# DLRM tower, one core: lookups run whole, row transposes in pairs, and one of a lookup's eight one-hots made by ScalarE

## Chip, core and metric

One core of a Trainium2 chip runs the whole program. The metric is the device time of one execution in microseconds, the median over runs. The core has five engines that run their own instruction streams in order and meet at semaphores: TensorE (PE in the profile, its weight loads PEld), VectorE (DVE), ScalarE (ACT), GpSimd (POOL) and SyncE (SP), which here only issues transfers.

## What is computed

2048 samples have 128 dense features and 26 ids, one for each of 26 embedding tables of width 128. The 27 vectors of a sample (dense features first) are multiplied with each other, the 351 products of different vectors are set behind the dense features, the dense features are added once more, and three layers follow. Cut to what matters:

```
e = stack([tbl_f[ids[:, f]] for f in range(26)], axis=1)
combined = concatenate([dense[:, None, :], e], axis=1)
inter = einsum('bfd,bgd->bfg', combined, combined)[:, iu, ju]   # 351 pairs
h = concatenate([dense, inter, dense], axis=1)
h = maximum(h @ W_top1 + b_top1, 0)      # 607 -> 512
h = maximum(h @ W_top2 + b_top2, 0)      # 512 -> 256
y = h @ W_top3                           # 256 -> 1
```

## The kernel before

The 2048 samples are 16 tiles of 128, in five blocks of 2, 4, 4, 4 and 2 tiles (blocks 0 to 4). A block's embeddings come in two ways. Eleven tables of 1000 rows (nine in blocks 0 and 4) are **looked up** on TensorE: a table lies in SBUF in eight chunks of 128 rows, as a high and a low part, and for each chunk VectorE makes a one-hot matrix (128 rows by the block's 512 or 256 samples), by comparing the ids with the row numbers (`hots`, L580). TensorE multiplies it with both parts (`look`, L400 and L401), 16 matmuls into one PSUM bank, and ScalarE copies the bank to `emb` (`look_out`, L496). There are eight one-hot buffers, and one-hot n uses buffer n % 8, so the last of every lookup uses the last buffer. A lookup is issued in two halves of four chunks, with step names `("look", k, 0)` and `("look", k, 1)`. The lookups are numbered through: 0 to 8 are block 0's, 9 to 19 block 1's, 20 to 30 block 2's, 31 to 41 block 3's and 42 to 50 block 4's. The ids of a lookup are loaded by SP, broadcast to 128 partitions, into one of three buffers (`lids`, L331). They are padded to a multiple of three, so a one-hot of 512 samples is 513 wide.

The other vectors are **gathered** by GpSimd, 128 rows a transfer (L377), into seven row slots of four vectors each; the dense rows come by SP (`drow`, L338). A group of three or four is transposed by TensorE (`embed`, L411) and copied to `emb` by ScalarE (L508, and L505 for the dense ones). GpSimd starts a block's gathers, from block 2 on, when the last gram of the block before is done.

When a block's vectors are in place, TensorE does the products of each tile (`gram`, 128 small matmuls, L430), VectorE transposes them (`turn`, L590) and ScalarE picks the pairs (`pairs`, L519 to L526). Then come the layers of that block, which are mixed on TensorE with the lookups of the next block: the dense part of layer 1 (`l1` with c = 3, L457), three transposes of the pairs (`z`, L442) that ScalarE copies (L536), the rest of layer 1 (`l1` with c = 0, 1, 2), ScalarE's bias and Relu (`h1`, L542), layer 2 (`l2`, L468), ScalarE again (`h2`, L547) and layer 3 (`l3`, L476). `l2` with n = 0 waits for two of the four `h1`.

The order is made by a planner. Each step gets a due time by formulas, all steps are sorted by it, and each engine issues its own parts of the steps in that order. `begins(b)` and `ends(b)` bound a block on that scale, `last_rows(b)` is when its first gram is due. ScalarE's part of a lookup (`look_out`) is due 0.01 after its second half. The due times are only an order; they are not times of the chip. The four PSUM banks for lookups, transposes and z are dealt out by the same sorted list.

Of the kernel before, what the change touches and what calls it, by code (L numbers as in the profile page):

```python
# [48 lines left out]
def dlrm_tower(nc, dense, ids_gathered, ids_looked_up, tables, w1_dense, w1_pairs, b1, w2, b2, w3, out):  # L49
# [27 lines left out]
    CHUNKS = 8  # L77
# [25 lines left out]
    WEIGHTS_AT = 24.0  # L103
    L3_LATER, EARLY = 9.0, 12.0

# [9 lines left out]
    def look_time(k, h):  # L115
        b, i = LOOKS[k]
        if b == 0:
            return 9.0 + (5.3 if BLOCK_TILES[0] == 4 else 3.6) * (i + h / 2)
        return begins(b) + 4.8 + (last_rows(b) - begins(b) - EARLY) / BLOCK_LOOKUPS[b] * (i + h / 2)

    def embed_time(t, e):
        b = BLOCK_OF[t]
        groups = BLOCK_TILES[b] * len(GROUP[t])
        g = GROUP_NO[t, e] - GROUP_NO[FIRST_TILE[b], 0]
        return last_rows(b) - (groups - 1 - g) * (last_rows(b) - begins(b) - 7.9) / (groups - 1)

# [6 lines left out]
    for k in range(len(LOOKS)):  # L133
        if LOOKS[k][0] > 0:
            at(look_time(k - LIDS, 1) + 2.0, "lids", k)
        at(max(look_time(k - 1, 1) + 0.02, begins(LOOKS[k][0]) + 4.0) if k else -6.5, "hots", k, 0)
        at(look_time(k, 0) + 0.02 if k else -6.4, "hots", k, 1)
        for h in range(2):
            at(look_time(k, h), "look", k, h)
        at(look_time(k, 1) + 0.01, "look_out", k)  # L140
# [5 lines left out]
    for b in range(BLOCKS):  # L146
        rows_at, first = last_rows(b), FIRST_TILE[b]
        for j in range(BLOCK_TILES[b]):
            t = first + j
            at(rows_at - 3.0 if j == 0 else rows_at + 0.5 + 3.6 * (j - 1), "gram", t)  # L150
            at(rows_at + 0.4 if j == 0 else rows_at + 0.5 + 3.6 * j + 0.1, "turn", t)
            at(rows_at + 0.5 + 3.6 * (j + 1) + 0.2, "pairs", t)
        after = ends(b)
        at(after + 0.1, "l1", b, 3)
        for c in range(3):
            at(after + 5.5 + 0.1 * c, "z", b, c)
            at(after + 6.5 + (0.5 + 0.9 * BLOCK_TILES[b]) * c, "l1", b, c)
        part = BLOCK_TILES[b] / 4
        for n in range(N1):
            at(after + 7.0 + (9.0 + 1.0 * n) * part, "h1", b, n)  # L160
            at(after + 7.6 + (11.0 + 1.8 * n) * part, "l2", b, n)
        at(after + 8.0 + 17.5 * part, "h2", b)
        at(after + 8.0 + 17.5 * part + L3_LATER, "l3", b)
# [22 lines left out]
    with ctx:  # L186
# [38 lines left out]
        b2_sb = sb("b2_sb", [128, N2])  # L225
        row_number = sb("row_number", [128, CHUNKS])
        row_number_i = sb("row_number_i", [128, CHUNKS], i32)
        y_rows = sb("y_rows", [1, BLOCK])
# [36 lines left out]
        table_low = sem("table_low")  # L265
        hot_ready = sem("hot_ready")
        all_turned, turn_done = sem("all_turned"), sem("turn_done")

# [6 lines left out]
        def run(parts):  # L275
            for what, *n in STEPS:
                if what in parts:
                    parts[what](*n)

        def emb_bank(use, wide=512):  # L280
# [34 lines left out]
        def _(sp):  # L315
# [11 lines left out]
            def load_lids(k):  # L327
                if k - LIDS >= BLOCK_LOOKUPS[0]:
                    sp.wait_ge(hot_ready, CHUNKS * (k - LIDS + 1))
                b, i = LOOKS[k]  # L330
                sp.dma_start(lids[:, k % LIDS, :, 0:PADDED[b] // PARTS],  # L331
                             ids_looked_up[i:i + 1, LID_AT[b]:LID_AT[b + 1]].to_broadcast([128, PADDED[b]])) \
                    .then_inc(lids_in[k % LIDS], 16)
# [22 lines left out]
        def _(pool):  # L356
# [5 lines left out]
                               base=0, pattern=[[-1, 128]], channel_multiplier=1).then_inc(const_ready, 1)  # L362
            pool.tensor_copy(row_number[:, :], row_number_i[:, :]).then_inc(const_ready, 1)
            pool.wait_ge(first_ids_in, 16)
            for t in range(TILES):
# [22 lines left out]
        def _(pe):  # L388
            def look(k, h):
# [6 lines left out]
                for c in range(h * CHUNKS // 2, (h + 1) * CHUNKS // 2):  # L396
                    n = k * CHUNKS + c
                    pe.wait_ge(hot_ready, n + 1)
                    cols = slice(DIM * c, DIM * c + DIM)
# [87 lines left out]
        def _(act):  # L487
            def high(i):
                act.wait_ge(raw_in[i], 16)
                act.activation(table_hl[:, i, 0, :], raw[:, i, 1, :], ACT.Copy).then_inc(table_high, 1)  # L490

            def look_out(k):
                b, i = LOOKS[k]
# [55 lines left out]
            def l3(b):  # L549
# [7 lines left out]

            run({"high": high, "look_out": look_out, "embed": embed, "pairs": pair_copies, "z": z,
                 "h1": h1, "h2": h2_out, "l3": l3})
# [3 lines left out]
        def _(dve):  # L563
# [5 lines left out]
            def hots(k, h):  # L569
# [5 lines left out]
                wide = PADDED[b]  # L575
                ids = first_lids[:, i, :] if b == 0 else lids[:, k % LIDS, :, 0:wide // PARTS]
                for c in range(h * CHUNKS // 2, (h + 1) * CHUNKS // 2):
                    n = k * CHUNKS + c
                    wait(dve, hot_used, n - HOTS + 1)
                    dve.tensor_scalar(hot[:, n % HOTS, 0:wide], ids,  # L580
                                      row_number[:, c:c + 1], None, ALU.is_equal).then_inc(hot_ready, 1)
# [65 lines left out]
```

## Time and profile before

| | |
|---|---|
| runs shown | median 409.91 us (409.7 to 411.49) |
| the profiled execution | 408.49 us, its span 406.7 us |
| TensorE busy | 375.6 us (92%) |
| VectorE busy | 291.5 us (72%) |
| GpSimd busy | 236.6 us (58%) |
| ScalarE busy | 149.7 us (37%) |
| mean granted TensorE clock | 0.98 of 2.4 GHz |

The span goes from the first to the last instruction of the profiled execution; its time has 1.8 us more around it. Matmuls are pipelined, so a busy TensorE can still go at the pace of another engine: the distance between the starts of two matmuls tells more than their length. In a timeline the columns are start (us from the span's start), length (us), engine, line, operation, output and inputs, shape, how many were merged, and in brackets the idle time before and what ended it.

### The profile page before, as it was taken

To read this page: it belongs to the slowest core of one execution; us is meant where nothing else is said; L and a number is where in the kernel's file an instruction comes from. 1 tells how busy PE (TensorE), PEld (TensorE's weight loads), DVE (VectorE), ACT (ScalarE), POOL (GpSimd) and SP (SyncE) were. 2 spreads that over 40 slices of the span, in tenths; PEclk is the share of its full clock that TensorE was granted. 3 is DMA by queue.
4 is the path that set the end of the run, shared out by engine and by line. 5 is a ranking of instruction groups with operands and counts; after the bars stand their busy time and mean duration, and the time that the engine had idled before them with its cause. 6 is when DMAs were issued, how large, how long until landed. Compare 5 with 4: busy or idle time off the path is not lost.

```text
span 406.7 us, 8383 instructions
## 1 busy us (share of the span) xinstructions
PE 375.6 (92%) x3480; PEld 282.9 (70%) x3480; DVE 291.5 (72%) x470; ACT 149.7 (37%) x357; POOL 236.6 (58%) x256
## 2 busy tenths in 40 slices
PE   6688879899998999899999899989999899999877
PEld 6676866687657955557777866657676877667865
DVE  3699669589994797559994699457996487567330
ACT  3355523344433241325443233244444233234422
POOL 6777777777760067777773047777775037775000
PEclk9699899999999999999999999999999999999989
DMA  5897322424432013323343012323332002232000
GB/s 146 298 381 216 71 57 59 82 62 91 85 74 39 5 39 86 65 54 83 78 89 68 3 27 63 90 56 84 65 84 67 9 19 61 69 68 57 3 0 0
DMA packets 31763, 31.05 MB, mean 76 GB/s; under 512 B 21898, under 2 KB 25740, under 8 KB 31726
## 3 DMA queue, kind: packets, MB, share of 16 engines
q1 hardware_dynamic: 23780, 14.25, 15.2%
q0 software_dynamic: 7936, 16.27, 14.7%
q8 instruction: 27, 0.44, 0.5%
q14 instruction: 10, 0.08, 0.1%
q10 hardware_dynamic: 10, 0.01, 0.0%
HBM read 30.50 MB, written 0.01 MB: 75 GB/s over the span
## 4 chain that ended last, share of the span: by engine, by line
PE 83%; DVE 7%; ACT 4%; DMA 3%; issue 2%; SPq 0%; DVEq 0%
PE emb_ps L400 22%; PE emb_ps L401 19%; PE mix_ps L457 10%; PE emb_ps L430 8%; PE mix_ps L430 8%; PE mix_ps L468 7%; PE emb_ps L411 6%; DMA first_lids<-ids_looked_up 3%; DVE turned L590 3%; DVE hot L580 3%; PE mix_ps L476 2%; PE emb_ps L442 2%; DVE table_hl L566 1%; ACT emb L508 1%; ACT emb L496 1%
## 5 line engine op out<-in xcount | busy, mean ns | idle before, releaser
L377 POOL DMA_INDIRECT rows<-table,gather_ids x248 | 235.6, 950 | 136.2 <-issue 72.0
L580 DVE TENSOR_SCALAR hot<-lids,row_number 128x513 fp32r<-128x513 int16 (+1 forms) x336 | 203.5, 683 | 43.9 <-PE emb_ps L401 43.8
L400 PE MATMUL emb_ps<-hot,table_hl 128*128 128x512 f32 (+1 forms) x408 | 162.2, 407 | 12.8 <-DVE hot L580 12.7
L401 PE MATMUL emb_ps<-hot,table_hl 128*128 128x512 f32 (+1 forms) x408 | 144.0, 361 | 0.0
L400 PEld LDWEIGHTS emb_ps<-hot,table_hl 128*128 128x128 f32 x408 | 79.3, 194 | 50.4 <-DVE hot L580 25.8
L401 PEld LDWEIGHTS emb_ps<-hot,table_hl 128*128 128x128 f32 x408 | 79.7, 195 | 9.8 <-issue 3.1
L496 ACT ACTIVATE emb<-emb_ps 128x512 f32<-128x512 f32 (+1 forms) x51 | 49.5, 972 | 94.9 <-PE emb_ps L401 94.8
L508 ACT ACTIVATE emb<-emb_ps 128x512 f32<-128x512 f32 (+1 forms) x68 | 46.1, 686 | 46.7 <-PE emb_ps L411 46.7
L590 DVE STREAM_TRANSPOSE turned<-mix_ps 32x832 uint32<-32x832 uint32 (+1 forms) x24 | 25.2, 1050 | 30.0 <-PE mix_ps L430 29.6
L457 PE MATMUL mix_ps<-z_x,w_sb 128*128 128x512 f32 (+3 forms) x120 | 44.6, 518 | 0.0
L411 PE MATMUL emb_ps<-ident,rows 128*128 128x128 f32 x264 | 40.3, 277 | 0.0
L411 PEld LDWEIGHTS emb_ps<-ident,rows 128*128 128x128 f32 x264 | 32.4, 142 | 9.0 <-issue 3.6
L430 PE MATMUL emb_ps<-emb 128*64 128x52 f32 x1024 | 31.5, 221 | 5.3 <-ACT emb L508 5.3
L590 DVE STREAM_TRANSPOSE turned<-emb_ps 32x832 uint32<-32x832 uint32 (+1 forms) x24 | 25.2, 1050 | 14.0 <-PE emb_ps L430 13.6
L430 PEld LDWEIGHTS emb_ps<-emb 128*64 128x64 f32 x1024 | 30.8, 138 | 6.4 <-ACT emb L508 6.4
L468 PE MATMUL mix_ps<-h_x,w_sb 128*128 128x512 f32 (+1 forms) x80 | 30.2, 512 | 4.3 <-ACT h_x L542 4.3
L457 PEld LDWEIGHTS mix_ps<-z_x,w_sb 128*128 128x128 f32 (+1 forms) x120 | 22.8, 196 | 15.0 <-issue 12.9
L430 PE MATMUL mix_ps<-emb 128*64 128x52 f32 x1024 | 31.5, 221 | 1.0 <-ACT emb L496 1.0
L430 PEld LDWEIGHTS mix_ps<-emb 128*64 128x64 f32 x1024 | 30.6, 138 | 2.1 <-ACT emb L496 2.1
L519 ACT ACTIVATE pairs<-turned 128x110 f32<-128x110 f32 (+4 forms) x80 | 13.3, 242 | 44.4 <-DVE turned L590 44.4
L580 DVE TENSOR_SCALAR hot<-first_lids,row_number 128x256 fp32r<-128x256 int16 x72 | 23.3, 392 | 5.1 <-DMA first_lids<-ids_looked_up 5.1
L468 PEld LDWEIGHTS mix_ps<-h_x,w_sb 128*128 128x128 f32 x80 | 14.5, 189 | 13.3 <-issue 6.7
(29 smaller groups left out, 131.3 us busy)
## 6 DMA issues: line engine op xcount, KB each, us to landing
raw<-table SPq DMA_DIRECT2D x11, 512.0 KB, 14.2
lids<-ids_looked_up SPq DMA_DIRECT2D x33, 128.2 KB, 4.1
rows<-table,gather_ids POOLq DMA_INDIRECT x248, 2.6
rows<-dense SPq DMA_DIRECT2D x16, 64.0 KB, 1.8
lids<-ids_looked_up SPq DMA_DIRECT2D x9, 64.5 KB, 4.1
first_lids<-ids_looked_up SPq DMA_DIRECT2D x1, 576.0 KB, 11.4
w_sb<-w_pairs SPq DMA_DIRECT2D x2, 256.0 KB
w_sb<-w SPq DMA_DIRECT2D x1, 512.0 KB
```

The costliest lines, as they stand in the source:

```text
L377: pool.indirect_dma_start(out=rows[:, use % ROW_SLOTS, q, :], out_offset=None, in_=tables[GATHERED[g]], in_offset=bass.IndirectOffsetOnAxi ...
L400: pe.matmul(bank, table_hl[:, i, 0, cols], hot[:, n % HOTS, 0:WIDE[b]], start=(c == 0), stop=False)
L401: pe.matmul(bank, table_hl[:, i, 1, cols], hot[:, n % HOTS, 0:WIDE[b]], start=False, stop=(c == CHUNKS - 1)).then_inc(hot_used, 1)
L411: last = pe.transpose(emb_bank(use)[:, 128 * q:128 * q + 128], rows[:, n % ROW_SLOTS, q, :], ident[:, :])
L430: last = pe.matmul(gram_ps[t % 2][64 * g:64 * g + 64, col:col + 2 * SIDE], emb[:, at_pair + 1:at_pair + 65], bass.AP(emb, at_pair, [[EMB_W ...
L457: last = pe.matmul(layer_bank(n, WIDE[b]), w1_sb[0:KCH[c], c, 128 * n:128 * n + 128], x, start=(c == 3), stop=(c == 2))
L468: last = pe.matmul(layer_bank(m, WIDE[b]), w2_sb[:, n, 128 * m:128 * m + 128], h1_x[:, n, 0:WIDE[b]], start=(n == 0), stop=(n == N1 - 1))
L496: act.activation(bass.AP(emb, EMB_AT[b] + i, [[EMB_WIDE, 128], [PAIR_WIDE, WIDE[b] // 2], [SECOND, 2]]), bank.rearrange("p (u e) -> p u e" ...
L508: act.activation(bass.AP(emb, at_pair + first, [[EMB_WIDE, 128], [PAIR_WIDE, 64], [SECOND, 2], [1, n]]), bank[:, 0:128 * n].rearrange("p ( ...
L519: act.activation(pairs[:, PLACE[t], col:col + BAND * wide].rearrange("p (r s) -> p r s", r=BAND), turned[:, slot, r0:r0 + BAND, r0 + BAND ...
L580: dve.tensor_scalar(hot[:, n % HOTS, 0:wide], ids, row_number[:, c:c + 1], None, ALU.is_equal).then_inc(hot_ready, 1)
L590: last = dve.transpose(turned[part, t % 2, :, :].rearrange("p r (h q) -> p r h q", h=GRAM_BANKS).bitcast(u32), grams[:, SIDE * right:SIDE ...
```

## The change

- The planner's due times: the two halves of a lookup are now 0.05 apart, so hardly a step is due between them (from block 1 on); the first group of each pair of embeds gets the due time of the second, so two groups of transposes run in a row; the first gram of a block is due 1.0 earlier, and the lookups of a block are spread over 2.0 less (`EARLY`).
- From block 1 on (the second block), the last of a lookup's eight one-hots is made by ScalarE (`last_hot`) instead of VectorE, with two operations: the absolute difference of id and row number (Abs with a bias of minus the row number), and 1 minus that, cut at zero (Relu). The second waits for the first by a semaphore of its own (`apart`). GpSimd makes the column `minus_row` once.
- The waits for one-hots are split in two semaphores, one for each maker.

```diff
-    L3_LATER, EARLY = 9.0, 12.0
+    L3_LATER, EARLY = 9.0, 14.0
...
-        return begins(b) + 4.8 + (last_rows(b) - begins(b) - EARLY) / BLOCK_LOOKUPS[b] * (i + h / 2)
+        return begins(b) + 4.8 + (last_rows(b) - begins(b) - EARLY) / BLOCK_LOOKUPS[b] * i + 0.05 * h
...
         g = GROUP_NO[t, e] - GROUP_NO[FIRST_TILE[b], 0]
+        if groups - g > 2:
+
+            g += 1 - g % 2
...
+        if LOOKS[k][0] > 0:
+            at(max(look_time(k - 1, 1) + 0.02, begins(LOOKS[k][0]) + 4.0), "last_hot", k)
         for h in range(2):
             at(look_time(k, h), "look", k, h)
         at(look_time(k, 1) + 0.01, "look_out", k)
...
-            at(rows_at - 3.0 if j == 0 else rows_at + 0.5 + 3.6 * (j - 1), "gram", t)
+            at(rows_at - 4.0 if j == 0 else rows_at + 0.5 + 3.6 * (j - 1), "gram", t)
...
+        def by_scalar(n):
+
+            return n >= CHUNKS * BLOCK_LOOKUPS[0] and n % CHUNKS == CHUNKS - 1
...
             def load_lids(k):
                 if k - LIDS >= BLOCK_LOOKUPS[0]:
-                    sp.wait_ge(hot_ready, CHUNKS * (k - LIDS + 1))
+                    sp.wait_ge(hot_ready, hots_by(False, CHUNKS * (k - LIDS + 1)))
+                    sp.wait_ge(hot_by_act, hots_by(True, CHUNKS * (k - LIDS + 1)))
...
+            pool.wait_ge(const_ready, 2)
+            pool.tensor_scalar(minus_row[:, :], row_number[:, CHUNKS - 1:CHUNKS], -1.0, None, ALU.mult).then_inc(const_ready, 1)
...
-                    pe.wait_ge(hot_ready, n + 1)
+                    if by_scalar(n):
+                        pe.wait_ge(hot_by_act, hots_by(True, n + 1))
+                    else:
+                        pe.wait_ge(hot_ready, hots_by(False, n + 1))
...
+            def last_hot(k):
+                n = k * CHUNKS + CHUNKS - 1
+                wide, made = PADDED[LOOKS[k][0]], hots_by(True, n)
+                if made == 0:
+                    act.wait_ge(const_ready, 3)
+                act.wait_ge(lids_in[k % LIDS], 16 * len(range(k, BLOCK_LOOKUPS[0] - 1, -LIDS)))
+                wait(act, hot_used, n - HOTS + 1)
+                act.activation(hot[:, n % HOTS, 0:wide], block_ids(k), ACT.Abs, bias=minus_row[:, 0:1]).then_inc(apart, 1)
+                act.wait_ge(apart, made + 1)
+                act.activation(hot[:, n % HOTS, 0:wide], hot[:, n % HOTS, 0:wide].bitcast(fp32), ACT.Relu,
+                               scale=-1.0, bias=1.0).then_inc(hot_by_act, 1)
...
                 for c in range(h * CHUNKS // 2, (h + 1) * CHUNKS // 2):
                     n = k * CHUNKS + c
+                    if by_scalar(n):
+                        continue
```

## Rows read from the trace of the kernel before

**Rows 1.** The page's first part: busy us, share of the span, instructions.

```profile
PE 375.6 (92%) x3480; PEld 282.9 (70%) x3480; DVE 291.5 (72%) x470; ACT 149.7 (37%) x357; POOL 236.6 (58%) x256
```

**Rows 2.** The waits view: who waited for whom, us in total, times, longest.

```profile
PEld emb_ps L400 <- DVE hot L580: 25.8, 66, 1.2
...
PE mix_ps L468 <- ACT h_x L542: 4.3, 4, 1.4
```

**Rows 3.** Timeline of TensorE in block 2's second lookup, with one-hots lying ready.

```profile
155.38 0.39 PE L400 MATMUL emb_ps<-hot,table_hl 128*128 128x512 f32 x1
...
155.84 0.39 PE L400 MATMUL emb_ps<-hot,table_hl 128*128 128x512 f32 x1
```

**Rows 4.** Timeline of TensorE at the end of block 2's lookups, to the first gram.

```profile
217.00 0.50 PE L400 MATMUL emb_ps<-hot,table_hl 128*128 128x512 f32 x1
...
217.65 0.50 PE L400 MATMUL emb_ps<-hot,table_hl 128*128 128x512 f32 x1
...
220.25 0.27 PE L430 MATMUL mix_ps<-emb 128*64 128x52 f32 x2 [0.34 <-ACT emb L496]
```

**Rows 5.** Timeline of VectorE at the start of block 2's lookups.

```profile
146.75 7.95 DVE L580 TENSOR_SCALAR hot<-lids,row_number 128x513 fp32r<-128x513 int16 x12
```

**Rows 6.** Timelines of TensorE and ScalarE around one embed between two lookup halves.

```profile
156.53 0.40 PE L401 MATMUL emb_ps<-hot,table_hl 128*128 128x512 f32 x1
156.76 0.60 PE L411 MATMUL emb_ps<-ident,rows 128*128 128x128 f32 x4
...
157.43 0.39 PE L401 MATMUL emb_ps<-hot,table_hl 128*128 128x512 f32 x1
...
156.96 1.17 ACT L496 ACTIVATE emb<-emb_ps 128x512 f32<-128x512 f32 x1 [4.67 <-PE emb_ps L401]
157.88 0.74 ACT L508 ACTIVATE emb<-emb_ps 128x512 f32<-128x512 f32 x1
```

**Rows 7.** Timelines of TensorE and ScalarE around z in block 2.

```profile
149.86 0.40 PE L401 MATMUL emb_ps<-hot,table_hl 128*128 128x512 f32 x1
150.10 1.47 PE L442 MATMUL emb_ps<-ident,pairs 128*128 128x128 f32 x12
151.41 1.10 PE L457 MATMUL mix_ps<-z_x,w_sb 128*128 128x512 f32 x2
...
150.73 1.56 ACT L536 ACTIVATE z_x<-emb_ps 128x512 f32<-128x512 f32 x3 [2.63 <-PE emb_ps L442]
```

**Rows 8.** Timelines of ScalarE and TensorE around h1 and l2 0 in block 2.

```profile
171.28 1.25 ACT L542 ACTIVATE h_x<-mix_ps,b_sb 128x512 f32<-128x512 f32 x2
...
172.00 1.55 PE L468 MATMUL mix_ps<-h_x,w_sb 128*128 128x512 f32 x3 [1.31 <-ACT h_x L542]
```

**Rows 9.** Groups by line and form (busy us, mean ns of one, idle before).

```profile
L490 ACT ACTIVATE table_hl<-raw 128x1024 fp32r<-128x1024 f32 x11 | 11.5, 1048 | 11.2 <-DMA raw<-table 11.2
...
L522 ACT ACTIVATE pairs<-turned 128x1 f32<-128x1 f32 x16 | 3.0, 187 | 0.0
```

**Rows 10.** TensorE after its longer idle times, and both stretches' windows (PEclk: granted clock).

```profile
61.96 0.47 PE L400 MATMUL emb_ps<-hot,table_hl 128*128 128x512 f32 x1 [2.24 <-DVE hot L580]
392.15 1.11 PE L442 MATMUL emb_ps<-ident,pairs 128*128 128x128 f32 x4 [2.74 <-ACT pairs L526]
...
core 0: us, PE busy (x) PEld busy (x) DVE busy (x) ACT busy (x) POOL busy (x), PEclk, DMA share, GB/s
61.00:84.00 23.00, 20.57 (x96) 16.39 (x97) 18.73 (x29) 7.31 (x22) 17.22 (x19) 1.00 0.33 72
...
390.00:406.70 16.70, 12.04 (x50) 9.56 (x50) 0.72 (x1) 5.54 (x20) 0.00 (x0) 0.90 0.00 0
```

**Rows 11.** GpSimd's first and last gather of block 2, and the gathers' line among the DMA issues.

```profile
143.76 0.95 POOL L377 DMA_INDIRECT rows<-table,gather_ids  x1 [22.71 <-PE emb_ps L430]
...
217.59 0.95 POOL L377 DMA_INDIRECT rows<-table,gather_ids  x1 [0.30 <-issue]
...
rows<-table,gather_ids POOLq DMA_INDIRECT x248, 2.6
```

More of the change, by code:

```diff
@@ L226, in dlrm_tower @@
         row_number = sb("row_number", [128, CHUNKS])
+        minus_row = sb("minus_row", [128, 1])
         row_number_i = sb("row_number_i", [128, CHUNKS], i32)
@@ L266, in dlrm_tower @@
         hot_ready = sem("hot_ready")
+        apart, hot_by_act = sem("apart"), sem("hot_by_act")
         all_turned, turn_done = sem("all_turned"), sem("turn_done")
@@ L278, in run, with hots_by, block_ids @@
                     parts[what](*n)
+        def by_scalar(n):
+            return n >= CHUNKS * BLOCK_LOOKUPS[0] and n % CHUNKS == CHUNKS - 1
+        def hots_by(scalar, n):
+            return sum(by_scalar(m) == scalar for m in range(n))
+        def block_ids(k):
+            b, i = LOOKS[k]
+            return first_lids[:, i, :] if b == 0 else lids[:, k % LIDS, :, 0:PADDED[b] // PARTS]
         def emb_bank(use, wide=512):
@@ L556, in l3 @@
                 act.dma_start(out[samples(b), :].rearrange("s o -> o s"), y_rows[:, 0:WIDE[b]]).then_inc(y_out, 16)
-            run({"high": high, "look_out": look_out, "embed": embed, "pairs": pair_copies, "z": z,
+            run({"high": high, "last_hot": last_hot, "look_out": look_out, "embed": embed, "pairs": pair_copies, "z": z,
                  "h1": h1, "h2": h2_out, "l3": l3})
@@ L575, in hots @@
                 wide = PADDED[b]
-                ids = first_lids[:, i, :] if b == 0 else lids[:, k % LIDS, :, 0:wide // PARTS]
+                ids = block_ids(k)
                 for c in range(h * CHUNKS // 2, (h + 1) * CHUNKS // 2):
                     n = k * CHUNKS + c
+                    if by_scalar(n):
+                        continue
                     wait(dve, hot_used, n - HOTS + 1)
```

## The prediction

> **What bounds the kernel now.** I read the page's busy shares first [rows 1]: TensorE is busy 92% of the span, VectorE 72%, ScalarE 37%. So TensorE is the path, and the change can only win what TensorE idles or crawls. The waits view says for whom it waits [rows 2]: most often for VectorE's one-hots (L580), 66 times, then, four times, for ScalarE's copies of h1 (L542). The 25.8 us of the first line are idle time of the weight loads, not of the matmuls. What a wait costs is read from the timeline: where one-hots lie ready, a one-hot's two matmuls (L400, L401) take 155.84 - 155.38 = 0.46 us [rows 3]; where TensorE is at VectorE's pace they take 217.65 - 217.00 = 0.65 [rows 4], which is VectorE's period: (7.95 - 0.75) / 11 = 0.655 [rows 5]. So each slow one-hot costs 0.19. I counted the wide gaps: 20 at the end of block 1, 11 and 10 at the end of blocks 2 and 3, 5 at the end of block 4 (256 wide, 0.13 each), and 3 in the first lookup of each of these blocks. Everywhere else TensorE is fed. The VectorE limit at the blocks' ends is thus worth 20 x 0.176 + 11 x 0.17 + 10 x 0.18 + 5 x 0.13 = 7.8 us in all (the mean is a little under 0.19, as the first gap of a run is partial).
>
> **The planner's order is part of the change.** Every engine runs its steps in the order of their due times, so I worked the formulas through. For block 2 the old ScalarE order is z copies (136.72 to 136.92), look_out 20 (138.79); and later h1 0, h1 1, h1 2 (147.22 to 149.22), look_out 22 (149.85). The new one is look_out 20 (136.08), last_hot 21 (136.09), then the z copies; and look_out 22 (146.77), last_hot 23 (146.78), then h1 0. On TensorE the first lookup now runs whole ahead of z, and lookup 22 runs whole between l1 2 and l2 0. Blocks 1, 3 and 4 have the same shape. ScalarE is in order, so TensorE's next layer waits for what stands ahead of its operand there.
>
> **Part 1, one-hots by ScalarE.** Removed: 42 of 336 VectorE operations, so a lookup needs 7 x 0.655 = 4.6 us there instead of 5.2, against TensorE's 8 x 0.46 = 3.7 plus a pair of embeds about every lookup (0.87, below): the two are level, and I take the whole 7.8 as won; some of it may stay (0 to 2). Added: 84 ScalarE operations. No row has Abs or Relu from SBUF at 513 wide. A copy takes 1048 ns for 1024 elements and 187 ns for one [rows 9], so 0.84 ns an element and 0.62 us for 513; h1's Relu, which has a bias operand, takes 0.67 where pairs of it step by 0.59 [rows 8]. The second operation waits for the end of the first (`apart`), so I take 0.70 + 0.06 + 0.62 = 1.4 us for the pair. The bounds are 1.0 (two copies of 0.52, the step of the z copies: (1.56 - 0.52) / 2 [rows 7]) and 1.7. While TensorE is in lookups alone the pair is covered: it may start when the former lookup is done and its look_out is through, and must be ready 3.2 us later, and 0.43 + 0.92 + 1.4 = 2.75.
> The Trainium skill, page "ScalarE: Activation LUTs", section Rules for kernel authors, speaks against this part: it would leave relu and arithmetic to VectorE. Its formula in What ACT_TABLE_LOAD costs (186 or 280 ns + 0.833 ns an element, 93 ns overlap) would give an estimate of 1.3 to 1.4 us for the pair, so its sum would be the one below.
>
> **Part 2, the z copies behind look_out and last_hot.** From the last L401 of a lookup to its look_out is 156.96 - 156.53 = 0.43 us, and the next ScalarE operation begins 157.88 - 156.96 = 0.92 later [rows 6]. From the first z copy to l1 0 is 151.41 - 150.73 = 0.68 [rows 7]. New: 0.43 + 0.92 + 1.4 + 0.68 = 3.43 us from the last lookup matmul to l1 0. Without the queue, as now: 151.41 - 149.86 = 1.55 [rows 7]. Loss 1.9 us in blocks 2 and 3, the same taken in block 1, and 1.0 in block 4, whose look_out and one-hot are half as wide: 6.7 us. Behind the z copies nothing else is due; TensorE waits for them and VectorE, with eight buffers full, for TensorE.
>
> **Part 3, h1 behind look_out and last_hot.** After l1 2 TensorE has lookup 22 to do, then l2 0, which needs h1 0 and h1 1. They can only start after 0.43 + 0.92 + 1.4 = 2.75; the second comes 0.59 later, and l2 0 0.72 after the first of such a pair begins now (172.00 - 171.28 [rows 8]): 2.75 + 0.59 + 0.72 = 4.06, less the 0.23 at which l2 0 could follow. So 3.8 us idle, against 1.3 now [rows 8]: loss 2.5 in each of blocks 2 and 3. Blocks 1 and 4 lie between 0 and 2.5: in block 1 TensorE still has l1 2 and two embeds ahead of l2 0, and block 4's ScalarE steps are short; I take 0.6 each. Sum 6.2 (5 to 8).
>
> **Part 4, whole lookups and paired transposes.** The first lookup now runs eight one-hots at VectorE's pace ahead of z, not four: 3 more slow ones (the eighth is ScalarE's, made while the pairs of the last tile wait), 3 x 0.19 in three blocks and 0.45 in block 4: 2.1 us lost. An embed between lookup matmuls costs 157.43 - 156.53 - 0.46 = 0.44 [rows 6], and twelve transposes in a row 151.41 - 150.10 = 1.31, so 0.44 for four as well [rows 7]: pairing wins nothing; between 0 and 0.1 us a pair, I take 0. At the ends of blocks 2 and 3 a third embed goes under the last look_out, where TensorE idles 0.34 before gram now [rows 4]: 0.7 won. The row slots come free later, since the first of a pair waits for the second. In block 1 GpSimd's gather for group (4, 1) then waits some 5 us for embed (2, 2), but its rows are wanted 15 us later; in blocks 2 and 3 the slots are free in time. SP's dense-row load waits for a later embed too, and the id loads behind it are due tens of us before use. New `minus_row` on GpSimd lies in its wait for the first ids. Block 0's order changes only around VectorE's one-hots, which set its end: 0, with 0.5 either way. `gram` 1 us and EARLY 2 us earlier only shape the order above.
>
> **The sum.** Lost 6.7 + 6.2 + 2.1 = 15.0; won 7.8 + 0.7 = 8.5, of which I let 0.5 stay: +7.0 by the terms. Following block 2 step by step from 146.75 [rows 5] to its first gram put that gram at 222.4 for the 220.25 of now [rows 4], +2.1 where its terms (1.9 + 2.5 + 0.6 - 1.9 - 0.35) have +2.75, since some losses overlap. Taking that off in both such blocks, but rounding up, I take +6. The profiled execution took 408.49 us (span 406.7): 414.5.
> **The clock.** The granted clock was 1.2 GHz in about a fifth of the last 16.7 us (0.90 as a mean), just after TensorE had idled 2.74 us; after 2.24 us of idling at 61.96 it stayed at 2.4 GHz (1.00) [rows 10]. The new idling of 3.8 us in blocks 2 and 3 is longer than either, so I expect a stretch at 1.2 GHz after each, with the price of that one: 0.10 x 16.7 = 1.7 us. Two make 3.4: 408.49 + 6 + 3.4 = 417.9. The runs shown have a median 1.4 us above the profiled execution; I leave that within the range.
> The Trainium skill, page "TensorE: Matmul & The Clock Gate", Part 1, has the same mechanism: idling throttles, activity releases. By that rule it is the 417.9; this trace agrees at 392.15, and does not show the 3.8 us case.
>
> **Rivals.** (a) The stalls come and the clock holds: 414.5. For it: 2.24 us did no harm [rows 10]. (b) Faster: ScalarE's pair is not on the path. The place is ScalarE's queue between look_out and the z and h1 copies; were the pair free, block 2 would lose 0.5 + 1.0 + 0.5 and win 2.2, block 1 would win some 3, and the sum is about -4: 404.5. Each 0.1 us of the pair is worth some 0.7 to 0.8 us over the eight places, so it decides at a pair of 0.5 to 0.6 us. For it speaks that ScalarE is busy 37% [rows 1]; against it, that two operations of 513 elements don't fit into 0.6 [rows 9]. It can't go much lower: GpSimd's gathers of block 2 run from 143.76 to 217.59 plus 2.6 us to land [rows 11], some 4 us before their last rows are used now. (c) In between, a pair of about 0.6 us or half of the stalls covered: 407 to 410. (d) The change doesn't do what it says because Abs needs another function table than Copy and Relu: two loads at each of 42 lookups, well over 430; one load served Copy and Relu here, which doesn't tell about Abs.
>
> **How the numbers follow.** Chances: forecast 0.45, (a) 0.26, (b) 0.14, (c) 0.12, (d) 0.03. A change of 0.5% (2 us) is about what a measurement of this kernel can tell. Faster is (b), 0.14; same is (c), 0.12; the rest, 0.74, slower. The range takes in (a), the upper half of (c), more than two slow-clock stretches and a pair at 1.7 us: 408 to 421.5.
>
> **What would show it.** VectorE's period in the tail should stay 0.655 with every eighth one-hot ScalarE's, and the wide gaps at the blocks' ends should go. TensorE's wait for z_x (L536 of before) should appear in the waits view with about 1.9 us each, and its wait for h_x grow from 1.3 to 3.8 in two blocks. A row of Abs and Relu gives the pair. The granted clock should read under 1.00 right after the h1 waits. I am wrong if the pair is well under 1 us, if the waits for z_x and h_x are no longer than now, or if the blocks' ends gain more than 8 us.

## The result and the profile after

The changed kernel takes 418.0 us (416.39 to 420.46) beside 409.98 us (408.11 to 411.49) for the kernel before: ratio 1.0194, 95% interval 1.0167 to 1.0221, so it is slower by 8 us. Its profiled execution took 416.53 us (span 414.7), 8.04 more than the 408.49 of the one before.

The first part of the page after, beside [rows 1]:

```profile
PE 372.9 (90%) x3480; PEld 287.2 (69%) x3480; DVE 266.0 (64%) x428; ACT 190.1 (46%) x441; POOL 236.4 (57%) x257
```

The 42 VectorE operations are gone (x470 to x428, 25.5 us less busy), and 84 ScalarE operations stand for them (x357 to x441, 40.4 us more busy). TensorE is busy 2.7 us less, and yet the span is 8.0 us longer: the loss is idle time of TensorE. The waits view after, beside [rows 2], names it (who waits for whom, us in total, times, longest):

```profile
PEld emb_ps L424 <- DVE hot L618: 12.3, 28, 1.2
...
PE mix_ps L492 <- ACT h_x L578: 9.0, 4, 3.5
...
POOL rows L398 <- PE emb_ps L435: 8.7, 9, 5.0
...
PE mix_ps L481 <- ACT z_x L572: 5.6, 4, 1.9
```

The waits of the weight loads for VectorE's one-hots fell from 66 to 28 in number; the wait for h1 grew from 4.3 to 9.0 us, and a wait for z of 5.6 us is new: 10.3 us more behind ScalarE. What ScalarE does at that time is seen in its timeline in block 2, first around z, then around h1:

```profile
152.38 1.13 ACT L532 ACTIVATE emb<-emb_ps 128x512 f32<-128x512 f32 x1 [3.34 <-PE emb_ps L425]
153.29 0.69 ACT L523 ACTIVATE hot<-lids,minus_row 128x513 fp32r<-128x513 int16 x1
154.01 0.63 ACT L525 ACTIVATE hot<-hot 128x513 fp32r<-128x513 f32 x1
154.55 1.54 ACT L572 ACTIVATE z_x<-emb_ps 128x512 f32<-128x512 f32 x3
...
174.12 1.11 ACT L532 ACTIVATE emb<-emb_ps 128x512 f32<-128x512 f32 x1 [6.40 <-PE emb_ps L425]
175.01 0.69 ACT L523 ACTIVATE hot<-lids,minus_row 128x513 fp32r<-128x513 int16 x1
175.73 0.63 ACT L525 ACTIVATE hot<-hot 128x513 fp32r<-128x513 f32 x1
176.26 2.40 ACT L578 ACTIVATE h_x<-mix_ps,b_sb 128x512 f32<-128x512 f32 x4
```

Both times ScalarE had been idle (3.34 and 6.40 us) until the lookup's last matmul let look_out (L532) start; then come look_out, Abs (L523) and Relu (L525), and only then what TensorE waits for. The four h1 (L578) had their inputs by 170.3 us, when the last l1 matmul ended, and lay behind a step that wasn't ready before 174.12. TensorE's timeline has the other side; the end of the block's lookups, the first gram and the wait for h1 in block 3 stand in it as well:

```profile
151.95 0.40 PE L425 MATMUL emb_ps<-hot,table_hl 128*128 128x512 f32 x1
152.18 1.47 PE L466 MATMUL emb_ps<-ident,pairs 128*128 128x128 f32 x12
155.18 1.12 PE L481 MATMUL mix_ps<-z_x,w_sb 128*128 128x512 f32 x2 [1.53 <-ACT z_x L572]
...
173.68 0.40 PE L425 MATMUL emb_ps<-hot,table_hl 128*128 128x512 f32 x1
177.56 0.70 PE L492 MATMUL mix_ps<-h_x,w_sb 128*128 128x512 f32 x1 [3.48 <-ACT h_x L578]
...
221.82 0.39 PE L425 MATMUL emb_ps<-hot,table_hl 128*128 128x512 f32 x1
222.05 0.40 PE L424 MATMUL emb_ps<-hot,table_hl 128*128 128x512 f32 x1
222.28 0.40 PE L425 MATMUL emb_ps<-hot,table_hl 128*128 128x512 f32 x1
222.52 1.47 PE L435 MATMUL emb_ps<-ident,rows 128*128 128x128 f32 x12
223.93 0.27 PE L454 MATMUL mix_ps<-emb 128*64 128x52 f32 x2
...
275.34 1.12 PE L492 MATMUL mix_ps<-h_x,w_sb 128*128 128x512 f32 x2 [3.48 <-ACT h_x L578]
```

At the end of the lookups TensorE goes at 222.28 - 221.82 = 0.46 us a one-hot, for 0.65 before [rows 4]. The first gram of block 2 is nevertheless at 223.93 instead of 220.25 [rows 4]. The stretch from the last gram of a block to the first of the next shows where the 8 us came up: to block 1, 68.0 us for 68.7 before; to block 2, 80.8 for 76.8; to block 3, 79.1 for 76.8; to block 4, 48.8 for 46.9. That is 7.5 us in all; another 0.5 lies in the grams of block 1.

Blocks 2 and 3 do the same work with the same waits (3.48 and 3.48 at l2 0), and differ by 1.7 us. The windows right behind those two waits tell why (columns as in [rows 10]):

```profile
178.00:182.00 4.00, 4.00 (x7) 1.58 (x6) 0.00 (x0) 0.67 (x2) 2.90 (x4) 0.57 0.42 93
276.00:280.00 4.00, 4.00 (x13) 2.15 (x12) 0.38 (x1) 0.44 (x1) 2.90 (x4) 1.00 0.45 92
```

TensorE's granted clock was at 1.2 of 2.4 GHz for most of the first (0.57, 7 matmuls) and full in the second (1.00, 13 matmuls). The profiled execution has a mean clock of 0.984 (before: 0.983). The runs of the changed kernel at 0.984 took 416.4 to 416.9 us, those at 0.979 took 417.6 to 419.1, the one at 0.971 took 420.5: by these means most runs have about one such stretch more than the profiled one.

### The profile page after: what moved, and what is told of

Same layout as the page of the kernel before. It is cut to its first block, busy times and chain, and to the rows that moved or that the text cites. A ratio compares the mean times of both kernels' runs of the same rounds, so it can differ in the third digit from the quotient of the medians.

```text
span 414.7 us, 8507 instructions
## 1 busy us (share of the span) xinstructions
PE 372.9 (90%) x3480; PEld 287.2 (69%) x3480; DVE 266.0 (64%) x428; ACT 190.1 (46%) x441; POOL 236.4 (57%) x257
## 3 DMA queue, kind: packets, MB, share of 16 engines
q0 software_dynamic: 7936, 16.27, 14.5%
## 4 chain that ended last, share of the span: by engine, by line
PE 78%; DVE 8%; ACT 6%; issue 4%; DMA 3%; SPq 0%; DVEq 0%
PE emb_ps L424 20%; PE emb_ps L425 18%; PE mix_ps L481 10%; PE emb_ps L454 7%; PE mix_ps L454 7%; PE mix_ps L492 7%; PE emb_ps L435 6%; DVE hot L618 3%; DMA first_lids<-ids_looked_up 3%; DVE turned L628 3%; DVE table_hl L602 2%; PE mix_ps L500 2%; ACT hot L523 1%; ACT hot L525 1%; ACT emb L544 1%
## 5 line engine op out<-in xcount | busy, mean ns | idle before, releaser
L618 DVE TENSOR_SCALAR hot<-lids,row_number 128x513 fp32r<-128x513 int16 (+1 forms) x294 | 178.3, 683 | 71.2 <-PE emb_ps L425 71.1
L424 PE MATMUL emb_ps<-hot,table_hl 128*128 128x512 f32 (+1 forms) x408 | 155.9, 392 | 13.9 <-DVE hot L618 13.3
L425 PE MATMUL emb_ps<-hot,table_hl 128*128 128x512 f32 (+1 forms) x408 | 143.7, 361 | 0.0
L424 PEld LDWEIGHTS emb_ps<-hot,table_hl 128*128 128x128 f32 x408 | 78.5, 192 | 41.1 <-DVE hot L618 12.3
L532 ACT ACTIVATE emb<-emb_ps 128x512 f32<-128x512 f32 (+1 forms) x51 | 49.2, 965 | 121.4 <-PE emb_ps L425 121.2
L425 PEld LDWEIGHTS emb_ps<-hot,table_hl 128*128 128x128 f32 x408 | 78.8, 193 | 13.3 <-issue 3.1
L544 ACT ACTIVATE emb<-emb_ps 128x512 f32<-128x512 f32 (+1 forms) x68 | 42.3, 667 | 20.2 <-PE emb_ps L435 19.3
L492 PE MATMUL mix_ps<-h_x,w_sb 128*128 128x512 f32 (+1 forms) x80 | 31.3, 535 | 9.0 <-ACT h_x L578 9.0
L435 PE MATMUL emb_ps<-ident,rows 128*128 128x128 f32 x264 | 34.8, 274 | 0.0
L628 DVE STREAM_TRANSPOSE turned<-emb_ps 32x832 uint32<-32x832 uint32 (+1 forms) x24 | 25.2, 1049 | 14.5 <-PE emb_ps L454 14.1
L435 PEld LDWEIGHTS emb_ps<-ident,rows 128*128 128x128 f32 x264 | 30.3, 141 | 5.7 <-issue 2.9
L523 ACT ACTIVATE hot<-lids,minus_row 128x513 fp32r<-128x513 int16 (+1 forms) x42 | 27.0, 643 | 0.0
```

The costliest lines, as they stand in the source:

```text
L424: pe.matmul(bank, table_hl[:, i, 0, cols], hot[:, n % HOTS, 0:WIDE[b]], start=(c == 0), stop=False)
L425: pe.matmul(bank, table_hl[:, i, 1, cols], hot[:, n % HOTS, 0:WIDE[b]], start=False, stop=(c == CHUNKS - 1)).then_inc(hot_used, 1)
L435: last = pe.transpose(emb_bank(use)[:, 128 * q:128 * q + 128], rows[:, n % ROW_SLOTS, q, :], ident[:, :])
L492: last = pe.matmul(layer_bank(m, WIDE[b]), w2_sb[:, n, 128 * m:128 * m + 128], h1_x[:, n, 0:WIDE[b]], start=(n == 0), stop=(n == N1 - 1))
L523: act.activation(hot[:, n % HOTS, 0:wide], block_ids(k), ACT.Abs, bias=minus_row[:, 0:1]).then_inc(apart, 1)
L532: act.activation(bass.AP(emb, EMB_AT[b] + i, [[EMB_WIDE, 128], [PAIR_WIDE, WIDE[b] // 2], [SECOND, 2]]), bank.rearrange("p (u e) -> p u e" ...
```

## The experiments

The theory, called **queue theory**: ScalarE works in order, and the lookup's look_out and last_hot, put ahead of z and h1, make TensorE wait; ScalarE's one-hots by themselves win. Its rival: the new order of TensorE's own steps, or ScalarE's one-hots wherever they stand, cost the time.

**Only last_hot behind z and h1** (look_out stays ahead). The planner's due time of last_hot is shifted where it falls among z, or between l1 and the last h1:

```diff
+    def behind(k, due):
...
+        if begins(b) + 4.8 < due < z_last:
+            return z_last + 0.001 * (due - begins(b))
+        if l1_last < due < h1_last:
+            return h1_last + 0.001 * (due - begins(b))
+        return due
...
-            at(max(look_time(k - 1, 1) + 0.02, begins(LOOKS[k][0]) + 4.0), "last_hot", k)
+            at(min(behind(k, max(look_time(k - 1, 1) + 0.02, begins(LOOKS[k][0]) + 4.0)), look_time(k, 1) + 0.005), "last_hot", k)
```

> The changed kernel, but ScalarE's two one-hot operations are due behind the z copies and (in blocks 2 to 4) behind the h1 steps; its copy of the lookup bank stays ahead of them. Queue theory (TensorE lost time because its next layer's operands stood behind the copy and the one-hot pair in ScalarE's order): TensorE's waits for z_x fall from 5.6 us to about 1.5, those for h_x from 9.0 to about 5.5, so some 7 us come back: 409 to 412. Order theory (whole lookups first, VectorE's pace there, paired transposes cost the time): 416 to 418. Clock theory (the stretches at 1.2 GHz are most of it): the waits shrink but the time stays over 414 unless the stretch after the h1 wait of block 2 goes.

Measured: 411.83 us (410.94 to 413.4), ratio 1.0069 (1.005 to 1.0088). TensorE's waits for z fell to 1.4 us in all, those for h1 to 6.0. TensorE's matmuls and the PSUM banks have the same order as in the changed kernel. So last_hot's place alone is worth 418.0 - 411.8 = 6.2 us by the medians, and 5.1 us by the two ratios (1.0194 and 1.0069 of 409 us).

**Both behind.** look_out is shifted by the same function, and last_hot without its upper bound:

```diff
-            at(min(behind(k, max(look_time(k - 1, 1) + 0.02, begins(LOOKS[k][0]) + 4.0)), look_time(k, 1) + 0.005), "last_hot", k)
+            at(behind(k, max(look_time(k - 1, 1) + 0.02, begins(LOOKS[k][0]) + 4.0)), "last_hot", k)
...
-        at(look_time(k, 1) + 0.01, "look_out", k)
+        at(behind(k, look_time(k, 1) + 0.01) if LOOKS[k][0] > 0 else look_time(k, 1) + 0.01, "look_out", k)
```

> As the run before it, but the copy of the lookup bank is due behind the z copies and the h1 steps too. Queue theory: no wait for z_x, waits for h_x at 2 us or less (block 1 keeps its own), no stretch at 1.2 GHz in the middle; 12 to 15 us come back: 403 to 406, faster than before the change. Order theory: 415 or more.

Measured: 402.64 us (401.83 to 403.26), ratio 0.9829 (0.9796 to 0.9861): 15 us under the changed kernel, with TensorE's matmuls in the same order, so it isn't that order that makes the changed kernel slower. (The PSUM banks are dealt out anew here, as they follow the place of look_out; in neither profile does a lookup, a transpose or z wait for a bank.) The wait for z is gone; of those for h1 one of 1.5 us is left, in block 1, where look_out and last_hot still stand ahead of h1. What is late next shows in TensorE's timeline of this kernel:

```profile
215.44 0.66 PE L446 MATMUL emb_ps<-ident,rows 128*128 128x128 f32 x4 [1.19 <-DMA rows<-table,gather_ids]
...
307.84 0.66 PE L446 MATMUL emb_ps<-ident,rows 128*128 128x128 f32 x4 [0.96 <-DMA rows<-table,gather_ids]
```

In blocks 2 and 3 the last gathered rows now come too late for their transposes.

**The order alone**: every one-hot is VectorE's again, the due times stay as changed.

```diff
-        if LOOKS[k][0] > 0:
-            at(max(look_time(k - 1, 1) + 0.02, begins(LOOKS[k][0]) + 4.0), "last_hot", k)
...
-            return n >= CHUNKS * BLOCK_LOOKUPS[0] and n % CHUNKS == CHUNKS - 1
+            return False
...
-                    sp.wait_ge(hot_by_act, hots_by(True, CHUNKS * (k - LIDS + 1)))
```

> The changed kernel's order with all one-hots made by VectorE again: the planner's part of the change alone. Queue theory: the bank's copy still stands ahead of z and h1 but the pair (1.25 us measured) is gone: waits for z_x about 0.7 us in total less than 2, for h_x about 5; VectorE's pace at the blocks' ends comes back (7.8 us) and the first lookups wait for an eighth one-hot: 415 to 419. If ScalarE's making of one-hots were itself the loss: 408 to 411.

Measured: 414.39 us (412.76 to 417.46), ratio 1.012 (1.0056 to 1.0185), a little under the expected range. With look_out alone ahead of them, the waits for z are 0.3 to 0.8 us and those for h1 2.2 in blocks 2 and 3.

**ScalarE's one-hots alone**: the due times are those of the kernel before.

```diff
-    L3_LATER, EARLY = 9.0, 14.0
+    L3_LATER, EARLY = 9.0, 12.0
...
-        return begins(b) + 4.8 + (last_rows(b) - begins(b) - EARLY) / BLOCK_LOOKUPS[b] * i + 0.05 * h
+        return begins(b) + 4.8 + (last_rows(b) - begins(b) - EARLY) / BLOCK_LOOKUPS[b] * (i + h / 2)
...
-        if groups - g > 2:
-            g += 1 - g % 2
...
-            at(rows_at - 4.0 if j == 0 else rows_at + 0.5 + 3.6 * (j - 1), "gram", t)
+            at(rows_at - 3.0 if j == 0 else rows_at + 0.5 + 3.6 * (j - 1), "gram", t)
```

> The old planner's order (halves of lookups, single transposes) with the last one-hot of each lookup made by ScalarE: the ScalarE part alone. Queue theory: the z copies stand ahead of the lookup's copy there and most of h1 too, so the 7.8 us of VectorE's pace are won and at most 2 are lost: 401 to 405. If ScalarE's one-hots cost time wherever they stand: 410 or more.

Measured: 403.43 us (402.04 to 404.59), ratio 0.9846 (0.9806 to 0.9887). There is no wait for z; those for h1 are 5.6 us for 4.3 before, as block 1's grew from 1.4 to 2.7. The ScalarE part wins 5.7 us; the order part loses 5.2; together they lose 8.0, since last_hot then lies in a queue that TensorE waits for.

**A third ScalarE operation in last_hot**, in the changed kernel:

```diff
-                act.wait_ge(apart, made + 1)
+                act.wait_ge(apart, 2 * made + 1)
...
-                               scale=-1.0, bias=1.0).then_inc(hot_by_act, 1)
+                               scale=-1.0, bias=1.0).then_inc(apart, 1)
+                act.wait_ge(apart, 2 * made + 2)
+                act.activation(hot[:, n % HOTS, 0:wide], hot[:, n % HOTS, 0:wide].bitcast(fp32), ACT.Relu).then_inc(hot_by_act, 1)
```

> The changed kernel with a third ScalarE operation in each last_hot, a Relu of what is already not negative, so that the one-hot stays the same and ScalarE needs some 0.6 to 0.7 us more for it (the second operation of the pair adds 0.54 us from start to start in the changed kernel's trace, and the wait for the end of the one before is in that). Queue theory: TensorE waits behind last_hot at eight places (the z copies and h1 of blocks 1 to 4, those of block 4 half as wide, block 1's h1 waited 1.5 us already), so 6 x 0.65 + 2 x 0.35 = 4.6 us more: 421 to 424 us, with the waits for z_x and h_x each longer by about 0.6. Rival (the slowdown comes from the order of TensorE's own steps, and ScalarE's one-hot is covered): the waits stay and the time is within 1.5 us of the changed kernel's 418.

Measured: 428.28 us (426.05 to 430.17), ratio 1.0458 (1.0415 to 1.0501): 10 us over the changed kernel, twice what was expected. The queue did what the theory says; TensorE's timeline has 4.14 where the changed kernel has 3.48:

```profile
183.01 2.93 PE L492 MATMUL mix_ps<-h_x,w_sb 128*128 128x512 f32 x3 [4.14 <-ACT h_x L580]
...
282.12 3.78 PE L492 MATMUL mix_ps<-h_x,w_sb 128*128 128x512 f32 x4 [4.14 <-ACT h_x L580]
```

All waits for z and h1 together grew by 4.5 us (5.6 to 8.0, and 9.0 to 11.1), as worked out. Most of the rest lies in the clock: the windows behind three of these waits (z in block 2, h1 in blocks 2 and 3) read

```profile
158.00:163.00 5.00, 4.73 (x7) 2.03 (x8) 0.10 (x1) 1.17 (x3) 3.78 (x5) 0.66 0.39 82
183.00:188.00 5.00, 4.99 (x9) 2.24 (x10) 0.00 (x0) 1.11 (x2) 3.77 (x4) 0.71 0.39 78
282.00:290.00 8.00, 7.88 (x14) 3.79 (x15) 0.53 (x1) 1.22 (x3) 5.25 (x6) 0.60 0.35 76
```

What is missing of the full clock there (one minus the granted clock, times the window) is 0.34 x 5 + 0.29 x 5 + 0.40 x 8 = 6.4 us, against 0.43 x 4 = 1.7 behind the same waits of the changed kernel; so some 4.7 us of the 10 are the clock's, if all of it costs time. TensorE also waits 1.4 us for a one-hot of ScalarE itself, for 0.5 in the changed kernel. That three of the waits would be followed by a stretch at 1.2 GHz, where the changed kernel has one, was in neither expectation.

**Paired transposes alone**, in the kernel before:

```diff
+        if groups - g > 2:
+            g += 1 - g % 2
```

> The kernel before with the paired transposes alone (the first group of each pair gets the due time of the second). Prediction: four transposes cost 0.44 us alone or in a row of twelve, so the pairing wins nothing: 409 to 411 us against some 409.5 of the kernel before. Rival: changing between transposes and lookups costs 0.1 us or more each time, some 20 changes fewer in blocks 1 to 4: 2 us faster or more, 407.5 or less. Second rival: row slots come free later, GpSimd's gathers wait and their rows end last: slower, over 412.

Measured: 404.58 us (403.46 to 407.59), ratio 0.9871 (0.9848 to 0.9893), 5.3 us faster where 0 was expected. Nor is it the rival's reason. In a row, the transposes cost what they did one by one; TensorE's timeline of this kernel:

```profile
164.09 1.04 PE L413 MATMUL emb_ps<-ident,rows 128*128 128x128 f32 x8
164.88 0.48 PE L402 MATMUL emb_ps<-hot,table_hl 128*128 128x512 f32 x1
...
165.19 0.39 PE L403 MATMUL emb_ps<-hot,table_hl 128*128 128x512 f32 x1
```

Eight delay the lookup by 0.79 us and its second matmul by another 0.08: 0.87, twice the 0.44 of four [rows 6]. But of the h1 waits (4.3 us in [rows 2]) only 1.4 us is left, in block 1. What had made TensorE wait before stands in ScalarE's timeline of the kernel before, between h1 0 and the two h1 of [rows 8]:

```profile
165.88 0.66 ACT L542 ACTIVATE h_x<-mix_ps,b_sb 128x512 f32<-128x512 f32 x1
170.72 0.67 ACT L508 ACTIVATE emb<-emb_ps 128x512 f32<-128x512 f32 x1 [4.19 <-PE emb_ps L411]
```

An embed's copy was due between h1 0 and h1 1, and waited 4.19 us for TensorE's transposes; h1 1 and h1 2 lay behind it. The pairing gives that embed a later due time, behind h1. To see whether this is the gain, **that one pair alone**:

```diff
+        if b > 0 and g == 2:
+            g += 1
```

> The kernel before with only the third group's transposes of each block from block 1 on (embed (6, 2) in block 2) moved to the due time of the fourth; the other embeds stay where they were. In the kernel before ScalarE copies that embed between h1 0 and h1 1, and TensorE then waits for h1 at l2 0. Queue theory of the pairing's gain: with this copy behind h1 the waits of 1.31, 1.31 and 0.26 us go, 2.9 in all or a little more: 405.5 to 407.5 us against some 409.5. Rival (the gain comes from transposes in a row, or from the other pairs): 408.5 to 410.5.

Measured: 405.57 us (404.5 to 406.75), ratio 0.9908 (0.9879 to 0.9938), 3.7 us faster. The waits in blocks 2 to 4 are gone, and h1 0, 1 and 2 run as their inputs come; ScalarE's timeline of this kernel:

```profile
166.31 0.66 ACT L544 ACTIVATE h_x<-mix_ps,b_sb 128x512 f32<-128x512 f32 x1
167.14 0.69 ACT L544 ACTIVATE h_x<-mix_ps,b_sb 128x512 f32<-128x512 f32 x1 [0.17 <-PE mix_ps L459]
168.00 0.69 ACT L544 ACTIVATE h_x<-mix_ps,b_sb 128x512 f32<-128x512 f32 x1 [0.17 <-PE mix_ps L459]
```

So one embed a block, moved from ahead of h1 to behind it, carries most of the pairing's gain. The other 1.6 us is not settled, as the intervals overlap: in the profiles the stretches to blocks 2, 3 and 4 are 1.8, 1.8 and 0.6 us shorter than before with all the pairs, and 1.6, 1.5 and 0.5 us with the one.

**Whole lookups alone**, in the kernel before: the edits of EARLY, of the halves and of the first gram, without pairing and without ScalarE's one-hots.

```diff
-    L3_LATER, EARLY = 9.0, 12.0
+    L3_LATER, EARLY = 9.0, 14.0
...
-        return begins(b) + 4.8 + (last_rows(b) - begins(b) - EARLY) / BLOCK_LOOKUPS[b] * (i + h / 2)
+        return begins(b) + 4.8 + (last_rows(b) - begins(b) - EARLY) / BLOCK_LOOKUPS[b] * i + 0.05 * h
...
-            at(rows_at - 3.0 if j == 0 else rows_at + 0.5 + 3.6 * (j - 1), "gram", t)
+            at(rows_at - 4.0 if j == 0 else rows_at + 0.5 + 3.6 * (j - 1), "gram", t)
```

> The kernel before with whole lookups, EARLY at 14 and the first gram 1 earlier; no pairing and every one-hot VectorE's. Its ScalarE order has look_out of each block's first lookup ahead of the z copies and look_out of the third ahead of h1, as the changed kernel has, without last_hot. Queue theory: the whole of the 5.2 us that order and pairing together cost comes from here: 413 to 416 us, with waits for z_x of about 0.8 us and for h_x of about 2.2 us in blocks 2 and 3. Rival: the pairing carries half or more of it: 409 to 412.

Measured: 415.7 us (414.85 to 416.9), ratio 1.0161 (1.0127 to 1.0194). Whole lookups alone cost 5.9 us, with waits for h1 of 2.3 us in blocks 2 and 3. In the profile the stretches to these blocks are 1.8 us longer than before, 1.3 of it by these waits (0.3 for z, 1.0 for h1); the remaining 0.5 is near the 0.57 that the prediction has for the first lookup at VectorE's pace ahead of z, which no run tests by itself. Adding the pairing to them (the order alone, ratio 1.012) wins at most little: the two intervals overlap. The embed's copy is then no longer what h1 waits for; look_out is.

**Gathers one gram sooner**, in the kernel with both behind:

```diff
-                    pool.wait_ge(grams_done, t)
+                    pool.wait_ge(grams_done, t - 1)
```

> The kernel with look_out and last_hot both behind the z copies and h1 (402.6 us), and GpSimd starts a block's gathers one gram earlier, that is after the last but one gram of the block before (3.7 us). If the gathers set that kernel's blocks 2 and 3 (TensorE waited 1.19 and 0.96 us for rows there): these waits go, 400 to 402 us. If something else is late next at the same place, or the earlier gathers hold up VectorE's turns: 402 to 404, with the idle time at another line.

Measured: 399.88 us (399.64 to 400.71), ratio 0.9769 (0.9739 to 0.9798). The waits for rows are gone, and the stretches to blocks 2 and 3 are 73.6 us each for 75.0 and 74.8. By its median this is the fastest kernel here, 2.3% under the one before.

**Pairs and ScalarE's one-hots, lookups in halves**: the two parts that won by themselves, together. The edits are those of ScalarE's one-hots alone, with the pairing left in.

> The kernel before with paired transposes and with ScalarE's one-hots, but lookups in halves as before (EARLY 12, first gram as before): in its order z, h1 0, h1 1 and h1 2 all stand ahead of the look_out and last_hot after them. Queue theory: no wait for z_x or h_x over 0.5 us, and the two gains (5.7 by ScalarE's one-hots alone, 5.3 by the pairing alone) add up to 398 to 400 us; where GpSimd's gathers end last in blocks 2 and 3, as in the kernel with both behind, a wait for rows appears and it is 400 to 402.5. Rival: the gains are the same gain and it stays at 403 to 405.

Measured: 401.65 us (400.6 to 404.08), ratio 0.9835 (0.9793 to 0.9877). There is no wait for z, and for h1 one only, 2.7 us in block 1 (not the 0.5 expected), where look_out and last_hot stand ahead of h1 once more: in its ScalarE timeline they run from 76.99 to 79.14 us, and then three h1 in a row; in block 3 TensorE waits 1.27 us for gathered rows. The gains don't add up in full (11 us would have been 398). **With the gathers one gram sooner**:

> The same as the run before with the gathers of a block started one gram earlier. If that one waits for rows: the wait goes, 397 to 399.5 us. If it doesn't: the same time within 1 us.

Measured: 400.09 us (399.69 to 401.52), ratio 0.9791 (0.9755 to 0.9827), a little over what was expected; the wait for rows is gone, and that for h1 in block 1 is still 2.7 us. Its interval overlaps with that of the run before, so the 1.6 us between them are not settled. It is as fast as the kernel with both behind and early gathers: whole lookups or halves make no difference that these runs can tell, once nothing stands ahead of z, and of h1 in blocks 2 to 4 (in block 1 the one still waits 1.5 us for h1, the other 2.7).

**The changed kernel once more**, unedited:

> The changed kernel once more, for a second profile: 416.4 to 420.5 us. The granted clock after the 3.5 us waits for h1 in blocks 2 and 3: in the first profile it fell to 1.2 GHz after block 2's alone, for 3.4 us. If the fall belongs to the wait itself it comes again after the same one, or after both; if the wait only makes it possible, it may come after block 3's, or after none, with the waits as long as they were.

Measured: 418.58 us. Its waits for h1 in blocks 2 and 3 are 3.48 us again. They end 1.0 us later than in the first profile, at 178.53 and 276.33, and the windows from there on read

```profile
178.53:182.53 4.00, 4.00 (x6) 1.69 (x7) 0.00 (x0) 1.11 (x2) 3.09 (x4) 0.57 0.45 97
276.33:280.33 4.00, 4.00 (x10) 2.00 (x11) 0.00 (x0) 1.11 (x2) 3.08 (x4) 1.00 0.52 102
```

Block 2's wait is followed by the stretch at 1.2 GHz in both profiles, block 3's in neither. In these two profiles this fall keeps to its place, though the waits are alike; another one, in block 1, did not (last section).

## Why the prediction was right in its sign, and where its steps missed

- **Part 1, ScalarE's one-hots.** Step right, pair a little too dear: Abs to Relu 154.01 - 153.29 = 0.72, Relu to the next 154.55 - 154.01 = 0.54, so 1.26 us for the 1.4 taken, well over the 0.5 to 0.6 from which rival (b) would have won. Neither operation has a function load about it, so rival (d) is out. The pace at the blocks' ends went as said (0.46, rows at 222). The part alone wins 5.7 us, for 7.8 by the terms: 1.9 in each of the stretches to blocks 2 and 3, as said; but of the 3.5 of block 1 nothing shows in that kernel's profile (69.1 us for 68.7), in which the clock fell twice there and the wait for h1 grew by 1.3 us, and of the 0.65 of block 4 hardly anything. A one-hot takes VectorE 0.655 us [rows 5] and ScalarE 1.26, yet the part wins, as VectorE set TensorE's pace there and ScalarE had time. The Trainium skill, page "ScalarE: Activation LUTs", section Rules for kernel authors, gives relu and arithmetic to VectorE for its speed; the trace agrees on the speed, but the measured 5.7 us decide against the rule here.
- **Part 2, z behind look_out and last_hot.** Right; in block 2 from the last lookup matmul to l1 0 it is 155.18 - 151.95 = 3.23 for 3.43, the 0.2 being the pair and the copy. The loss against 1.55 is 1.7 for 1.9.
- **Part 3, h1 behind look_out and last_hot.** Right in its mechanism and 1.5 us too large in its sum: the waits are 3.48 us for 3.8 in blocks 2 and 3, and in blocks 1 and 4 they grew by 0.1 and 0.3 us for 0.6 each. In all the wait for h1 grew by 4.7 us for 6.2.
- **Part 4, "pairing wins nothing".** This step failed. The price of the transposes was right (0.87 for eight); what was left out is that an embed carries a ScalarE copy, and that one such copy stood ahead of h1 before. The prediction's list of the old ScalarE order leaves out that embed, (6, 2), due between h1 0 and h1 1; it took the 1.31 us wait of [rows 8] as given, with the mechanism of parts 2 and 3 already in it, and never asked what stood ahead of h1 there. In the changed kernel the gain doesn't show, since look_out and last_hot took that place; by itself the pairing is worth 5.3 us, and one embed a block 3.7. The rest of part 4 came as said: in block 2 the eight one-hots of the first lookup take 152.18 - 147.31 = 4.87 us, 1.19 more than at 0.46 each, where the four ahead of z took 150.10 - 147.65 = 2.45 before, 0.61 more: 0.58 lost for 0.57. The 5.0 us wait of GpSimd for an embed came too, and cost nothing that shows.
- **The sum.** To block 2's first gram it was +2.1 by the step-by-step count; measured +4.0 with 1.7 for the clock, so +2.3, and +2.35 to block 3, where the clock held. To block 1: 1.9 + 0.6 + 0.57 - 3.5 = -0.4 by the terms, -0.7 measured. To block 4: 1.0 + 0.6 + 0.45 - 0.65 = +1.4 by the terms, +1.9 measured. In all +6 was taken, and 8.04 - 1.7 = 6.3 came without the clock.
- **The clock.** Two stretches of 1.7 us each were taken, one behind each wait for h1; in the profiled execution one came, at 1.7 us (block 2 against block 3), and behind block 3's wait, as long, none. This step missed by half, and the reading under it (2.24 us of idling harmless, 2.74 not [rows 10]) did not hold in later runs (last section). That the median was met within 0.1 us is partly luck: the profiled execution lies 417.9 - 416.5 = 1.4 us under the forecast, by a stretch too many less 0.3 in the terms, and the median 1.5 over the profiled execution, which the forecast had left out. The rival (a), 414.5, needed none. The Trainium skill, page "TensorE: Matmul & The Clock Gate", Part 1, says that an idle TensorE is throttled and that activity releases the throttle; the granted clock behind block 2's wait (0.57) agrees, and behind block 3's it stayed at 1.00.

## What to carry to other kernels

On an in-order engine ask of every wait, those that are already there included, what stands ahead of the awaited step and whether that was ready: an idle time of the producer just before ("ACT ... [6.40 <-PE ...]" ahead of h1) says that the queue's order, not the engine's load, makes the wait. When work is moved to an engine with idle time, put it behind the steps that the bounding engine waits for; here the same operations, with TensorE's in the same order, take 402.6 us with look_out and last_hot behind z and h1, and 418.0 with them ahead. And test the parts of a change one by one: two of the three (the pairing and ScalarE's one-hots) won by themselves, and the loss of the third hid both.

## What the runs showed that was not expected

The granted clock is no function of the wait's length alone. With waits of 2.2 us at l2 0 the order-alone kernel fell to 1.2 GHz behind both, and the whole-lookups kernel, with 2.3 us, behind neither; their windows behind the two waits, first the order alone, from 176.28 and 273.08 on,

```profile
176.00:181.00 5.00, 4.72 (x7) 2.03 (x8) 0.23 (x1) 1.38 (x3) 3.78 (x5) 0.66 0.38 79
273.00:278.00 5.00, 4.92 (x9) 2.14 (x9) 0.04 (x1) 1.18 (x3) 3.78 (x5) 0.66 0.43 83
```

and then whole lookups alone, from 177.99 and 273.70 on:

```profile
178.00:183.00 5.00, 5.00 (x15) 2.81 (x16) 0.74 (x2) 1.08 (x2) 3.78 (x4) 1.00 0.38 79
273.70:278.70 5.00, 5.00 (x15) 2.81 (x16) 0.72 (x2) 1.10 (x2) 3.78 (x4) 1.00 0.43 82
```

In these windows a stretch took some 1.7 us of clock, and 3.2 us behind one wait of 4.14 us. What it costs in time can be less: in block 1 TensorE waits 2.24 us for one-hots, after which the clock had stayed at 1.00 in the kernel before [rows 10]. Of the two profiles of the changed kernel the first has a fall behind that wait and the second none,

```profile
61.76:66.76 5.00, 5.00 (x15) 3.76 (x16) 5.00 (x8) 0.45 (x5) 3.78 (x5) 0.66 0.23 51
63.26:68.26 5.00, 5.00 (x18) 2.70 (x19) 5.00 (x8) 0.45 (x5) 3.78 (x5) 1.00 0.21 54
```

and the stretch to block 1 differs by 0.5 us only (68.0 and 67.5). VectorE is busy all the time there (5.00 of 5.00). And the 2.74 us of idling near the end, from which the forecast took its price, have no fall behind them in the kernel with both behind:

```profile
386.83:390.83 4.00, 3.96 (x20) 3.41 (x21) 0.00 (x0) 0.92 (x3) 0.00 (x0) 1.00 0.00 0
```

What decides whether a fall comes stays open.

The clock also pays when waits go. Taking look_out and last_hot from ahead of z and h1 removed 14.6 - 1.5 = 13.1 us of waits, and 2.1 us of waits for rows came up that were not late before: 11.0 us net. The spans of the two profiled executions (414.7 and 400.2 us) are 14.5 us apart. By their mean clocks, 0.984 and 0.991, some 3.0 us less of the full clock is missing, which would make it 14.0.
